# Two message-passing layers on a graph: the nodes' own terms moved into the edge loops, sums in products of 32 columns

**Profile.** One profiled execution on the slowest core, in us unless ns is written; L12 is line 12 of the kernel. 1 busy time (PEld: TensorE's weight loads), 2 busy tenths in 40 slices (PEclk: granted clock), 3 DMA queues, 4 the chain that ended last, 5 costly groups with the idle time before them and its releaser, 6 DMA issues. The chain is left out here.

```text
span 7533.4 us, 166762 instructions
## 1 busy us (share of the span) xinstructions
PE 5513.6 (73%) x58000; PEld 3892.2 (52%) x58001; DVE 2905.5 (39%) x7746; ACT 2945.2 (39%) x12216; POOL 3050.5 (40%) x3215
## 2 busy tenths in 40 slices
PE   6777777777777777777867777777777777777777
PEld 3555555555555555555644444444444444444445
DVE  3222222223222222223734444444444444444447
ACT  2333333333333333333344444444444444444443
POOL 3444444444444444443144434444444444434441
PEclk9777877778777777777977778878877877878886
DMA  3111111111111111112332222222222222222222
GB/s 85 41 42 42 41 42 42 42 42 42 42 41 41 42 42 42 42 41 42 104 81 65 64 62 68 65 64 67 68 64 64 67 65 66 67 64 67 69 65 80
DMA packets 356349, 430.11 MB, mean 57 GB/s; under 512 B 203299, under 2 KB 248649, under 8 KB 356113
## 3 DMA queue, kind: packets, MB, share of 16 engines
q0 software_dynamic: 156288, 329.79, 17.2%
q1 hardware_dynamic: 199618, 98.11, 5.4%
q10 hardware_dynamic: 400, 1.68, 0.1%
HBM read 405.56 MB, written 23.74 MB: 57 GB/s over the span
## 5 line engine op out<-in xcount | busy, mean ns | idle before, releaser
L415 POOL DMA_INDIRECT e_rows<-scratch_table,e_index x3136 | 2963.8, 945 | 4082.7 <-DMA e_index<-in_src 2738.3
L470 PE MATMUL e_sum<-e_match,e_msg 128*64 128x40 f32 (+2 forms) x50176 | 2734.3, 241 | 1669.7 <-issue 1634.4
L470 PEld LDWEIGHTS e_sum<-e_match,e_msg 128*64 128x64 f32 (+1 forms) x50176 | 2277.0, 139 | 2449.5 <-issue 2310.1
L438 ACT ACTIVATE e_match<-e_match,e_attr 128x40 f32<-128x40 f32 x10976 | 2482.5, 315 | 123.8 <-DMA e_attr<-in_edge_attr 90.9
L431 ACT ACTIVATE e_hidden<-e_h 100x512 f32<-100x512 f32 (+1 forms) x784 | 382.7, 488 | 4100.5 <-remote 2813.1
L461 PE MATMUL e_w<-k_fc,e_hidden 100*128 100x192 f32 (+1 forms) x4704 | 1682.7, 497 | 82.7 <-issue 76.3
L557 DVE TENSOR_TENSOR sums<-sums,e_sum 128x120 f32 (+1 forms) x784 | 234.5, 299 | 3465.0 <-remote 2959.9
L461 PEld LDWEIGHTS e_w<-k_fc,e_hidden 100*128 100x128 f32 (+1 forms) x4704 | 1054.6, 237 | 718.4 <-issue 684.6
L450 PE MATMUL e_h<-e_inputs,k_fc 128*100 128x512 f32 (+1 forms) x1568 | 928.8, 671 | 159.9 <-issue 120.6
L618 DVE TENSOR_TENSOR e_msg<-e_w,e_rows 128x512 f32<-128x512 f32 x784 | 538.7, 687 | 808.2 <-PE e_w L461 509.2
L626 DVE TENSOR_TENSOR e_msg<-e_w,e_rows 128x384 f32<-128x384 f32 x784 | 430.3, 549 | 0.0
(11 more groups left out here) (122 smaller groups left out, 1371.1 us busy)
## 6 DMA issues: line engine op xcount, KB each, us to landing
e_rows<-scratch_table,e_index POOLq DMA_INDIRECT x3136
e_inputs<-in_inputs SPq DMA_DIRECT2D x196, 256.0 KB
e_attr<-in_edge_attr SPq DMA_DIRECT2D x392, 24.0 KB
e_inputs<-in_inputs SPq DMA_DIRECT2D x196, 40.0 KB
e_index<-in_src SPq DMA_DIRECT2D x392, 4.0 KB
scratch_self<-m_h SPq DMA_DIRECT2D x10, 480.0 KB, 5.1
f_self<-scratch_self POOLq DMA_DIRECT2D x10, 480.0 KB, 4.9
m_xrow<-in_x POOLq DMA_DIRECT2D x10, 400.0 KB, 4.8
```

The source lines that it names most:

```text
L415: pool.indirect_dma_start(out=rows[j][:, t, :], out_offset=None, in_=table_dram, in_offset=bass.IndirectOffsetOnAxis(ap=index[q][:, c:c + ...
L438: last = nc.scalar.activation(match[j][:, t, c, :], match[j][:, t, 4, :], ACT.Copy, scale=attr[q][:, e0 + t, e:e + 1])
L470: return nc.tensor.matmul(out[rows, c0:c0 + n, :], m[:, t, f:f + rows.stop - rows.start], m5[:, t, which:which + n, :], start=(first and t ...
```

**Starting point.**

| | before |
|---|---|
| time, median of 3 runs (lowest, highest) | 7526.04 us (7524.38, 7558.62) |
| the profiled execution's own time | 7535.41 us |
| its span | 7533.4 us |
| TensorE matmul busy | 5513.6 us (73%) |
| VectorE, ScalarE, GpSimd busy | 2905.5, 2945.2, 3050.5 us |
| granted TensorE clock, mean | 0.793 |

**Reference program.**

```python
# layer 0 (layer 1 is alike, with 64 edge features, a cross product and gates)
s_s, s_v = own terms: xs*attr @ Ws_sc_a + xs*crystal @ Ws_sc_c, the same for xv
x1s, x1v = projected rows: the same with the l1 weights
weight = silu(edge_length_embedded @ W_fc1) @ W_fc2          # [E, 192]
gs, gv = x1s[edge_src], x1v[edge_src]
mid0a = w0 * gs * e_s
mid0b = w3 * (einsum('euc,ec->eu', gv, e_v) / SQRT3)
mid1a = w1[:, :, None] * gs[:, :, None] * e_v[:, None, :]
mid1b = w2[:, :, None] * gv * e_s[:, :, None]
agg = segment_sum(concatenate([mid0a, mid0b, mid1a, mid1b]), edge_dst) / 4
out = C_S * (s_s, s_v) + C_X * (agg @ l2 weights, masked, @ l3 weights)
x = layernorm(x + out)
# layer 1 only:
m_v3 = w5[:, :, None] * cross(ev, e1[:, None, :]) / sqrt(2)
```

**Change tried.** Setup: tables and weights come on two queues, x stays whole on chip, forty row buffers, all 50 tiles unrolled. The nodes' own terms are made inside the first 50 bodies of each edge loop (so each edge loop is now two loops, 50 and 48 bodies), and node rows stay on chip in `nodes`. The middle and the end are unrolled and read `sums` without a staging copy. The sums use products of 32 columns; layer 1's cross product becomes six products per tile with the scaled matches, and its edge weights are made by two products of 64 rows instead of one of 128 with zeros. The code for extra windows goes tile by tile. Gathered rows of layer 1 shrink from 224 to 160 numbers. The core of the diff:

```diff
@@ edge_phase, TensorE: edge weights
+                fc2, n = w[f"fc2_{L}"], layer.wn
                 for u in range(TPG // layer.tiles_per_product):
-                    c0, n = u * layer.tiles_per_product * WPITCH, w[f"fc2_{L}"].shape[1]
-                    last = nc.tensor.matmul(ps_w[j % 2][:, c0:c0 + n], hidden[j % 2][:, u * P:(u + 1) * P], w[f"fc2_{L}"][:, :],
-                                            start=True, stop=True)
+                    for h in range(layer.tiles_per_product):
+                        c0, k = (u + 2 * h) * WPITCH, fc2.shape[0] // layer.tiles_per_product
+                        last = nc.tensor.matmul(ps_w[j % 2][:, c0:c0 + n], hidden[j % 2][k * h:k * h + k, u * P:(u + 1) * P],
+                                                fc2[k * h:k * h + k, :], start=True, stop=True)
@@ edge_phase, TensorE: sums
-                for t in range(TPG):
-                    product(t, slice(0, 64), 0, 64, 0, n=3, first=True, end=(L == 0))
-                    product(t, slice(64, 128), 2, 0, 3, first=True)
-                    product(t, slice(64, 128), 0, 128, 3)
-                    if L == 1:
-                        product(t, slice(0, 64), 3, 320, 4, end=True)
-                        product(t, slice(64, 128), 3, 384, 4)
-                for t in range(TPG):
-                    product(t, slice(64, 96), 1, 192, 3, end=True)
-                    for c in range(3):
-                        last = product(t, slice(96, 128), 1, 224 + V * c, c, end=(c == 2))
+            def tile_sums(out, m, m5, opens, closes):
+                def product(g, c0, f, which, n=1, first=False, end=False):
+                    return nc.tensor.matmul(out[32 * g:32 * g + 32, c0:c0 + n, :], m[:, f:f + 32],
+                                            m5[:, which:which + n, :], start=first and opens, stop=end and closes)
+                product(0, 0, 64, 0, n=3, first=True)
+                product(1, 0, 96, 0, n=3, first=True)
+                product(2, 0, 128, 3, first=True)
+                product(3, 3, 224, 0, first=True)
+                if L == 0:
+                    product(2, 1, 160, 3)
+                    product(3, 3, 256, 1)
+                    product(0, 3, 0, 3, end=True)
+                    product(1, 3, 32, 3, end=True)
+                    product(2, 2, 192, 3, end=True)
+                    return product(3, 3, 288, 2, end=True)
+                product(2, 1, 160, 3)
+                product(3, 0, 352, 2)
+                product(0, 3, 0, 3, end=True)
+                product(1, 3, 32, 3, end=True)
+                product(2, 2, 320, 1)
+                product(3, 0, 480, 1)
+                product(2, 2, 448, 0)
+                product(3, 1, 384, 0)
+                product(2, 3, 256, 1)
+                product(3, 1, 416, 2)
+                product(2, 3, 288, 2, end=True)
+                return product(3, 2, 192, 3, end=True)
...
-            def sum_group(i, o):
+            def sum_group(i, o, with_base=False):
...
-                window_sums(j, match[j]).then_inc(sum_done, 1)
+                for t in range(TPG):
+                    last = tile_sums(ps_sum[j % 2], msg[j % 2][:, t, :], match[j][:, t, :, :], t == 0, t == TPG - 1)
+                if with_base:
+                    last = base(i)
+                last.then_inc(sum_done, 1)
                 with pe.If(extras):
...
                     with pe.Fori(0, extras) as x:
-                        pe.wait_ge(x_matched, before + x + 1)
-                        window_sums(j, match_x).then_inc(x_sum_done, 1)
+                        with pe.Fori(0, TPG) as t:
+                            pe.wait_ge(x_matched, TPG * (before + x) + t + 1)
+                            tile_sums(ps_sum[j % 2], msg_x, match_x, True, True).then_inc(x_sum_done, 1)
...
-            with pe.Fori(1, BODIES) as i:
+            with pe.Fori(1, NT) as i:
+                for j in range(GPB):
+                    hid(i, j)
+                    edge_weights(i, j - 1)
+                    sum_group(i, j - 2, j == 3)
+            with pe.Fori(NT, BODIES) as i:
@@ edge_phase, VectorE: messages of layer 1
-                    nc.vector.tensor_tensor(comps(cross_a), e3(3), comps(r[:, :, 96:192]), ALU.mult)
-                    nc.vector.tensor_tensor(comps(cross_b[:, :, :]), e3(2), comps(r[:, :, 128:224]), ALU.mult).then_inc(crossed, 1)
...
-                    nc.vector.tensor_tensor(m[:, :, 320:416], cross_a, cross_b[:, :, :], ALU.subtract).then_inc(subtracted, 1)
...
-                    last = nc.vector.tensor_tensor(comps(m[:, :, 320:416]), w_v(192), comps(m[:, :, 320:416]), ALU.mult)
+                    nc.vector.tensor_tensor(comps(m[:, :, 320:416]), w_v(192), comps(r[:, :, 64:160]), ALU.mult)
+                    last = nc.vector.tensor_tensor(comps(m[:, :, 416:512]), w_v(224), comps(r[:, :, 64:160]), ALU.mult)
@@ edge_phase: the nodes' own terms (new)
+            def base(i):
+                pe.wait_ge(base_in, BASE_LOADS * i + BASE_LOADS)
+                if L == 0:
+                    both = ps_base[:, 0:2 * D].rearrange("p (a n) -> p a n", a=2)
+                    nc.tensor.matmul(both[:, :, 0:V3], xb[:, 0:P], w["node_v0"][:, 192:384], start=True, stop=True)
+                    return nc.tensor.matmul(both[:, :, V3:D], xb[:, P:2 * P], w["node_s0"][:, 256:384], start=True, stop=True)
+                nc.tensor.matmul(ps_base[:, 0:V3], xb[:, 0:P], w["node_v1"][:, V3:2 * V3], start=True, stop=True)
+                return nc.tensor.matmul(ps_base[:, V3:V3 + S1], xb[:, P:2 * P], w["node_s1"][:, S:S + S1], start=True, stop=True)
@@ middle, TensorE (50 tiles unrolled; before: staged copies, own terms, a loop)
+                nc.tensor.matmul(both[:, :, V3:D], sums[:, 3, nodes_of], w["out0"][:, P:2 * P], start=True, stop=False)
+                nc.tensor.matmul(both[:, :, 0:2 * V], sums[:, 0, nodes_of], w["out0"][:, 0:P], start=False, stop=False)
...
```

More of the change, by code:

```diff
@@ L140, in setup_phase @@
[L140 to L148, removed]
+        h0 = sb("h0", [P, RING, D])
@@ L164, in _, with load, store @@
         def _(sp):
-            for name in DIRECT:
+            def load(c):
+                a, b = CHUNKS[c] * P, CHUNKS[c + 1] * P
+                sp.dma_start(x_v[0:V3, a:b], d["xT_v"][:, a:b]).then_inc(x_in[c], 16)
+            def store(c):
+                a, b = STORES[c], STORES[c + 1]
+                sp.wait_ge(h_ready, b)
+                at = a % RING
+                for odd in range(2):
+                    first, last = tile_of(a + odd), tile_of(b - 2 + odd) + 1
+                    sp.dma_start(d["table0"][first * P:last * P, :].rearrange("(k p) n -> p k n", p=P),
+                                 h0[:, at + odd:at + b - a:2, :]).then_inc(h_out if c else first_out, 16)
@@ L199, in load @@
[L199 to L209, removed]
+            nc.gpsimd.memset(w["ident"][:, :], 0.0).then_inc(made, 1)
@@ L211, in _ @@
+            nc.gpsimd.memset(minus[:, 0, MEAN:MEAN + 1], -1.0).then_inc(minus_made, 1)
+            nc.gpsimd.memset(minus[:, 1, MEAN - 34:MEAN - 33], -1.0).then_inc(minus_made, 1)
+            nc.gpsimd.iota(iota_i[:, :], [[1, WIN]], base=0, channel_multiplier=0).then_inc(iota_made, 1)
+            step = SUMW // PIECES
+            for c in range(BY_ACT, PIECES):
+                nc.gpsimd.memset(sums[:, :, c * step:(c + 1) * step], 0.0)
         @block.scalar
         def _(act):
-            act.dma_start(w["attr"][:, :, :], d["attr"]).then_inc(attr_in, 16)
@@ new lines, in _, with part @@
+            step = SUMW // PIECES
+            for c in range(BY_ACT):
+                nc.scalar.activation(sums[:, :, c * step:(c + 1) * step],
+                                     zero[:, :].unsqueeze(1).broadcast_to([P, 4, step]), ACT.Copy)
+            act.wait_ge(attr_in, 16)
+            def part(k):
+                act.wait_ge(node_mm, k + 1)
+                if k == RING:
+                    act.wait_ge(first_out, 32)
+                nc.scalar.activation(h0[:, k % RING, :], ps_node[k % BANKS][:, 0:D], ACT.Copy,
+                                     scale=w["attr"][:, tile_of(k), 0:1]).then_inc(part_ready, 1)
@@ new lines, in scale @@
+            def scale(name, c0, c1, factor):
+                nc.scalar.activation(w[name][:, c0:c1], w[name][:, c0:c1], ACT.Copy, scale=factor).then_inc(scaled, 1)
+            for k in range(NT):
+                part(k)
+                if k == 24:
+                    act.wait_ge(weights_in, 16 * len(OTHERS))
+                    act.wait_ge(node_in, 32)
+                if k >= 24 and k % 2 == 0 and k // 2 - 12 < len(SCALES):
+                    scale(*SCALES[k // 2 - 12])
+            act.wait_ge(out0_cleared, 1)
@@ L246, in _, with project @@
-            node_loop(pe, project)
+            pe.wait_ge(identity, 1)
+            for c in range(IDENTITIES):
+                nc.tensor.matmul(ps_out[:, 0:P], w["ident"][:, :], w["ident"][:, :], start=True, stop=True)
+            pe.wait_ge(node_in, 32)
```

(184 more changed lines are left out.)

955 lines of the change are left out of this document (466 added, 489 removed).

**Estimate beforehand.** TensorE was taken to bound both edge phases. 7526 - 140 (edge products) + 35 (loop code) - 195 (outside the edges) + 70 (nodes' own terms) = 7296 us; predicted 7300 us, range 6800 to 7880.

**Outcome.** The edit cost 1.5% of the run time.

The changed kernel takes 7651.84 us (median of 10 runs, 7648.34 to 7671.43) against 7544.25 us before (10 runs): the ratio is 1.0149, with a 95% interval of 1.0128 to 1.0171. It is slower by 1.5%, where 3% faster was forecast.

The account below looks back on a forecast made before the run.

Parts of the forecast that it names:

- TensorE sets the pace: Both edge phases, 3410 and 3635 us: TensorE busy about 73%, VectorE, ScalarE and GpSimd well under half.
- single products after waits of "issue" are late instructions: Second layer's edge phase: much of the time beyond undisturbed groups (9.3 against 4.8 us a group) read as instructions arriving late.
- allowed 35 us: Edge loop bodies: 10% fewer products in the first layer, 13% more in the second, applied to TensorE's idle time, add 35 us.
- The strongest way to the other side: Second layer's edges: if late instructions are the real limit, 13% more code costs 13% of 3635 us; time near 7880 us.
- alternating products of 32 columns overlap and take about 24 ns a record: Sum products in both edge loops: assumed 24 ns a record instead of 36 if alternating column groups lets them overlap.
- I took 140 us off: Both edge loops: changed sum products and halved second-layer weight products together save 140 us.
- the other parts save 195 us outside the edges: Parts outside the edges (195, 160 and 133 us): unrolled, without staging copies and reloads, they save 195 us together.
- the nodes' own terms cost 70 us in the loops: Edge loops: the nodes' own terms, now on TensorE there, cost some 70 us back.
- VectorE's cross product is off the path: Edge phases: the change removes cross products from VectorE, which does not set the pace; no saving was counted.

**Why the prediction was wrong.**

**The main cause.** The change turns the sums of a group from 56 into 80 matmul records in layer 0 and from 72 into 128 in layer 1, and while GpSimd's indirect gathers run, TensorE starts only about 4 records per us in both kernels and both layers (3.3 to 4.0), though the new ones are narrower and quicker. The gathers of two groups keep this up for 9.7 us, in which 39 of 132 records of layer 0 got done before and 38 of 180 after; the others must go in the time outside. The waits before the sums, for which no semaphore accounts, rose from 802 to 1250 us in layer 0 and from 832 to 1360 us in layer 1. Two kinds of runs show the cause from both sides. With a quarter of the gathers and TensorE's code unchanged, the changed kernel took 3549 us, and the kernel before with the same cut 4179 us: the order of the two turns. With only the split into 32 columns put into the kernel before, it took 7996 us for 7522 us on the same chip, though an undisturbed group (one with no gaps in it) became quicker (4.01 for 4.38 us in layer 0). How the 396 us that the edge loops lost divide between these waits, the lower clock and what falls into the gathers is not shown.

**That TensorE sets the pace, and that single products after waits of "issue" are late instructions:** the first was right. Of the second it is shown that records start late while gathers run, without a semaphore to wait for; that it is their instructions that arrive late stays a reading. I tied the lateness to the length of the code, counted 10% less and 13% more of it, and allowed 35 us. That step failed. The code was the same in the run with a quarter of the gathers, and the waits before the sums fell from 2610 to 182 us. The waits go with the gathers: 98% of the long gaps of layer 0 before lie between 2 us after a batch's first gather and 2 us after its last. The strongest way to the other side that I named, more code in layer 1 to 7880 us, had the right direction and the wrong mechanism; layer 0, which has less code, lost the most (275 us for 121).

Code that is fetched again in each turn of a loop, more slowly while gathers run, would be a rival between the two. The trace does not support it: of the two instruction queues, the larger moved 39 packets of 16 KB in the whole run, in bursts where a loop or a phase begins and none in the steady part of the loops. The Trainium skill's page "Runtime: NRT & Kernel Launch" (Instruction fetch mechanics) says that a taken branch out of the window of two pages forces a fetch; no refetch inside a loop shows on that queue.

**That alternating products of 32 columns overlap and take about 24 ns a record:** right in kind, and too careful. Undisturbed, 80 records take 1.30 us, 16 ns each, and the weight products of layer 1, split over two halves of the rows, took 1.13 us for 1.77. No run separates the alternation from the smaller width. The group alone went from 4.38 to 3.70 us in layer 0 and from 4.75 to 3.57 us in layer 1, worth 267 and 463 us over 392 groups each. The step that failed is to price the loop by its undisturbed group: I took 140 us off, and the edge loops took 396 us more. TensorE's busy time in the two edge phases fell by 102 and 320 us only, and its idle time rose by 369 and 432 us. One record that starts alone keeps TensorE busy for some 0.2 us, where 80 in a row take 16 ns each. The granted clock fell as well, from 0.78 and 0.80 to 0.73 and 0.72 in the two edge phases; after a gather, hidden and weight products took 2.0 and 2.2 us, where undisturbed ones take 1.1 and 1.5. What the clock cost was not measured apart.

**That the other parts save 195 us outside the edges:** right, and mis-sized. Setup, middle and end save 83, 136 and 72 us, 291 together.

**That the nodes' own terms cost 70 us in the loops:** mis-sized, as far as it shows. Bodies with them take 37.96 us and those without 37.47 in layer 0, 24 us over 49 bodies, but single bodies with them differ by some 4 us (standard deviation), so this is not clear of noise; in layer 1 (38.04 and 38.30) no cost shows.

**That VectorE's cross product is off the path:** right. VectorE went from 39% to 32% busy. TensorE waited 26 us in all for its messages in layer 1 before and not at all after, so no more than that came back.

**The range** (6800 to 7880 us) held the time; the direction and the 62% for faster did not. Waits of 1634 us (802 + 832) that no semaphore explained deserved a look at the other engines before the sum.

**What to carry to other kernels.**

While GpSimd issues indirect gathers, count TensorE's instructions and not its columns: a change that makes products quicker by making more of them can lose. Price a loop by what runs beside the waits, engine against engine over the same stretch, and not by its quickest turn. And don't let products of different column widths follow each other by turns.

**What the runs showed of the hardware that I had not expected.**

- Indirect gathers of 128 rows each slow TensorE's records to 3.3 to 4.0 per us in both kernels (about 4 to 5.6 in the runs with other sums or shorter rows) from about 2 us after they begin until about 2 us after they end. Gathering a tenth of the bytes changed nothing (7641 for 7652 us); a quarter of the gathers halved the time (3549 us). Through which path they reach TensorE's instructions stays open.
- Products of 64 and 32 columns by turns, 16 changes of width a group, made an undisturbed group 6.54 us instead of 3.70, with fewer products. The Trainium skill's page "TensorEngine Tiling (Array Packing)" (Key Properties) says that a change of tiling mode drains the engine. The runs are in line with it: doing all wide products first brought the group to 4.73 us. The drain itself does not show, and the order of the products changed with the width.
- The granted clock fell with the gaps and stayed low after them. Around the batch of gathers shown for the changed kernel it was 0.98 while products followed each other without a gap (2008 to 2015.8 us), 0.85 while they came in handfuls (to 2024.5 us), and 0.60 in the 5.4 us after that, near the lower of its two levels (1.2 and 2.4 GHz, 0.5 and 1.0), though TensorE was mostly busy again. It was 0.73 on average in the changed kernel, and 0.99 in the same kernel with a quarter of the gathers.
